# Loads, statistics and group order at the start, output groups in the middle, and the last tiles of a fused recurrent block and FFN on eight cores

## The diff under test

At the start two of the weight loads wait until the fourth and seventh piece of token load n = 1 have landed, the rest follow them, and the three groups of feature block 0 for the second token half come ahead of the block 1 groups; after the first group TensorE does the statistics of n = 1, and then the other 11 groups. The sum of squares becomes a column per 128 tokens (the squares are the stationary operand, one column of ones the moving one), so root and reciprocal work on 128x4; a product with the identity and four f32 matmuls with ones spread the result over all partitions into PSUM. The Newton step after the reciprocal is gone. The same work for n = 2, 3 moves to quartets 0, 1, 2, 4 and 8, 9, 10, 12. Six output groups instead of four begin on 14 tiles. In the last quarter of the last down projection each token tile takes its last two pairs together, and a root on a spare element stands ahead of the last LayerNorms.

```diff
-DIRECT = ((0, 0, PF), (0, 0, PZG), (0, 0, PZ), (1, 0, PF), (0, 1, PF), (0, 1, PZG), (0, 1, PZ), (1, 1, PF),
+DIRECT = ((0, 0, PF), (0, 0, PZG), (0, 0, PZ), (0, 1, PF), (0, 1, PZG), (0, 1, PZ), (1, 0, PF), (1, 1, PF),
           (1, 0, PZG), (1, 1, PZG), (1, 0, PZ), (1, 1, PZ))
...
             for i, (b, m) in enumerate(DIRECT_W):
+                if i in (1, 2):
+                    g.wait_ge(s_xs[1][3 if i == 1 else 6], 16)
...
                 for i in range(2):
-                    ins = t.matmul(psB[:, 0, :], one[:], sq[(8 * n + c) % 4][:, i, :],
-                                   start=(c == 0 and i == 0), stop=(c == 7 and i == 1))
+                    for j in range(4):
+                        ins = t.matmul(psB[:, 0, j:j + 1], sq[(8 * n + c) % 4][:, i, j * 128:(j + 1) * 128], one[:, 0:1],
+                                       start=(c == 0 and i == 0 and j == 0), stop=(c == 7 and i == 1),
+                                       skip_group_check=True)
                 ins.then_inc(s_ss, 1)
+
+            def spread(n):
+                t.wait_ge(s_rv, 3 * n + 3)
+                if n >= 1:
+                    t.wait_ge(s_xn, 16 * n)
+                for j in range(4):
+                    ins = t.matmul(psB[:, 1, j * 128:(j + 1) * 128], onef[:], dia[:, j, :], start=True, stop=True)
+                ins.then_inc(s_rb, 1)
...
-            for g in range(4):
-                direct(g)
+            spread(0)
+            direct(0)
             for c in range(8):
                 stat(1, c)
-            for g in range(4, ND):
+            spread(1)
+            for g in range(1, ND):
                 direct(g)
...
-                if q < 4:
-                    stat(2, 2 * q)
-                    stat(2, 2 * q + 1)
-                if 8 <= q < 12:
-                    stat(3, 2 * (q - 8))
-                    stat(3, 2 * (q - 8) + 1)
+                if q in (0, 1, 8, 9):
+                    for c in range(4):
+                        stat(2 if q < 2 else 3, 4 * (q % 2) + c)
+                if q in (3, 11):
+                    spread(2 if q == 3 else 3)
...
-            for dc in range(4):
-                out_part(0, dc, 0, 14)
+            for g in range(NB):
+                out_part(g // 4, g % 4, 0, 14)
             t.wait_ge(s_wo2, 32)
             t.wait_ge(s_gt, 4 * KP)
-            for dc in range(4):
-                out_part(0, dc, 14, 16)
+            for g in range(NB):
+                out_part(g // 4, g % 4, 14, KS)
...
+                    last = 2 if tc == 1 and dg == 3 else 0
+                    for p in range(8 - last):
                         t.wait_ge(s_of, off + 2 * KI + dg * 16 + 2 * p + 2)
                         for j in range(4):
+                            part(j, p)
+                    if last:
+                        t.wait_ge(s_of, off + 2 * KI + dg * 16 + 16)
+                        for j in range(4):
+                            part(j, 6)
+                            part(j, 7)
...
-                if q in (4, 12):
-                    root(2 if q == 4 else 3)
+                if q in (2, 10):
+                    root(2 if q == 2 else 3)
...
+            a.activation(warm[:], one[:, 0:1], AF.Sqrt)
...
-                v.tensor_scalar(var[:], psB[:, 0, :], 1.0 / D, EPS, ALU.mult, ALU.add).then_inc(s_rv, 1)
+                v.tensor_scalar(rst[:, 0, :], psB[:, 0, 0:4], 1.0 / D, EPS, ALU.mult, ALU.add).then_inc(s_rv, 1)
                 v.wait_ge(s_rt, n + 1)
-                v.reciprocal(rin[:], rin[:]).then_inc(s_rv, 1)
+                v.reciprocal(rst[:, 2, :], rst[:, 1, :]).then_inc(s_rv, 1)
+                if n >= 1:
+                    v.wait_ge(s_rb, n)
                 v.wait_ge(s_rv, b + 2)
-                v.scalar_tensor_tensor(nwt[:], rin[:], -0.5, rin[:], ALU.mult, ALU.mult).then_inc(s_rv, 1)
-                v.wait_ge(s_rv, b + 3)
-                v.tensor_mul(nwt[:], nwt[:], var[:]).then_inc(s_rv, 1)
-                v.wait_ge(s_rv, b + 4)
-                v.scalar_tensor_tensor(rin[:], nwt[:], 1.5, rin[:], ALU.add, ALU.mult).then_inc(s_rv, 1)
-                v.wait_ge(s_rv, b + 5)
+                v.tensor_mul(dia[:], idb[:].unsqueeze(1).broadcast_to([128, 4, 128]),
+                             rst[:, 2, :].unsqueeze(2).broadcast_to([128, 4, 128])).then_inc(s_rv, 1)
```

More of the change, by code:

```diff
@@ L199, in build_program @@
     sq = [at(f"sq{j}", [128, 2, 512], BF16, 104 + 2 * j) for j in range(4)]
-    var, rin, nwt = (at(n, [128, 512], F32, 96 + 2 * j) for j, n in enumerate(("var", "rin", "nwt")))
+    onef = at("onef", [128, 128], F32, 96)
+    dia = at("dia", [128, 4, 128], F32, 98)
+    rst = at("rst", [128, 3, 4], F32, 100)
     wo_a = at("wo_a", [128, 14, D], BF16, 0)
@@ L232, in build_program @@
     lst = at("lst", [128, 4, 4], F32, M + 1.6875)
+    warm = at("warm", [128, 1], F32, M + 1.75)
     psA = nc.alloc_psum_tensor("psA", [128, NB, 512], F32)
@@ L252, in build_program @@
     s_sq = sem("s_sq")
-    s_rt = sem("s_rt")
     s_cp = sem("s_cp")
@@ L259, in build_program @@
     s_vo = sem("s_vo")
+    s_rt = sem("s_rt")
+    s_rb = sem("s_rb")
     s_rv = sem("s_rv")
@@ L326, in _ @@
             g.memset(one[:], 1.0).then_inc(s_id, 1)
+            g.memset(onef[:], 1.0).then_inc(s_id, 1)
             g.wait_ge(s_xs[0][4], 16)
             for i, (b, m) in enumerate(DIRECT_W):
+                if i in (1, 2):
+                    g.wait_ge(s_xs[1][3 if i == 1 else 6], 16)
                 if i >= 4:
@@ L398, in stat @@
                 if c == 0 and n >= 1:
-                    t.wait_ge(s_rv, 5 * (n - 1) + 1)
+                    t.wait_ge(s_rv, 3 * (n - 1) + 1)
                 for i in range(2):
-                    ins = t.matmul(psB[:, 0, :], one[:], sq[(8 * n + c) % 4][:, i, :],
-                                   start=(c == 0 and i == 0), stop=(c == 7 and i == 1))
+                    for j in range(4):
+                        ins = t.matmul(psB[:, 0, j:j + 1], sq[(8 * n + c) % 4][:, i, j * 128:(j + 1) * 128], one[:, 0:1],
+                                       start=(c == 0 and i == 0 and j == 0), stop=(c == 7 and i == 1),
+                                       skip_group_check=True)
                 ins.then_inc(s_ss, 1)
+            def spread(n):
[5 more added lines that the diff above has]
+                ins.then_inc(s_rb, 1)
             def direct(g):
@@ L414, in direct @@
                 for k in range(16):
-                    if g in (0, 4):
+                    if g in (0, 3):
                         t.wait_ge(s_xn, 16 * h + k + 1)
@@ L419, in direct @@
                 ins.then_inc(s_mm, 1)
-            t.wait_ge(s_id, 1)
+            t.wait_ge(s_id, 2)
             for c in range(8):
                 stat(0, c)
-            for g in range(4):
-                direct(g)
+            spread(0)
+            direct(0)
             for c in range(8):
                 stat(1, c)
-            for g in range(4, ND):
+            spread(1)
+            for g in range(1, ND):
                 direct(g)
@@ L544, in _ @@
             t.wait_ge(s_gt, 4 * (KP - 1))
-            for dc in range(4):
-                out_part(0, dc, 0, 14)
+            for g in range(NB):
+                out_part(g // 4, g % 4, 0, 14)
             t.wait_ge(s_wo2, 32)
             t.wait_ge(s_gt, 4 * KP)
-            for dc in range(4):
-                out_part(0, dc, 14, 16)
+            for g in range(NB):
+                out_part(g // 4, g % 4, 14, KS)
             for tt in range(1, NTT):
                 for dc in range(4):
-                    out_part(tt, dc, 0, KS)
+                    if tt > 1 or dc >= 2:
+                        out_part(tt, dc, 0, KS)
                     if dc == 2:
@@ L573, in _, with part @@
                 for dg in range(4):
-                    for p in range(8):
+                    def part(j, p):
+                        g = g_dn(tc, dg, j)
+                        if p == 0:
+                            group_free(g)
+                        for i in range(8):
+                            k = p * 8 + i
+                            w = w_dn(tc, dg, 2 * p + i // 4)
+                            ins = t.matmul(psA[:, bank(g), :], hh[:, k, j * 128:(j + 1) * 128],
+                                           wd[w % NF][:, (i % 4) * 512:(i % 4 + 1) * 512], start=(k == 0), stop=(k == KI - 1))
+                        if p == 7:
+                            ins.then_inc(s_mm, 1)
+                        elif j == 3:
+                            ins.then_inc(s_pair, 1)
+                    last = 2 if tc == 1 and dg == 3 else 0
+                    for p in range(8 - last):
                         t.wait_ge(s_of, off + 2 * KI + dg * 16 + 2 * p + 2)
                         for j in range(4):
[L577 to L588, removed]
+                            part(j, p)
[4 more added lines that the diff above has]
+                            part(j, 7)
         @block.scalar
@@ L600, in root @@
             def root(n):
```

(52 more changed lines are left out.)

## The computation

```python
def _rmsnorm(x, w, eps):
    var = jnp.mean(jnp.square(x), axis=-1, keepdims=True)
    return x * jax.lax.rsqrt(var + eps) * w
...
xn = _rmsnorm(x, rms_w, EPS)
ga = jnp.einsum('btd,sd->bts', xn, Wga_w)
gb = jnp.einsum('btd,sd->bts', xn, Wgb_w)
out_gate = jax.nn.silu(ga) * gb
f = jax.nn.sigmoid(jnp.einsum('btd,sd->bts', xn, Wf_w) + Wf_b)
z = jnp.einsum('btd,sd->bts', xn, Wz_w) * jax.nn.sigmoid(jnp.einsum('btd,sd->bts', xn, Wzg_w))
h = _linear_scan(f.astype(jnp.bfloat16), z.astype(jnp.bfloat16))
gated = (out_gate.astype(jnp.bfloat16) * h).astype(jnp.float32)
y = jnp.einsum('bts,ds->btd', gated, Wout_w) + Wout_b
return y + residual
...
# FFN: weights are (int - 128) * scale per row, x is (4, 2048, 2048), I = 8192
h = jax.nn.silu(g) * u
return jnp.einsum('bsi,hi->bsh', h, Wd)
...
x = _layernorm(x + attn(x)); x = _layernorm(x + ffn(x))
```

## Baseline

| | |
|---|---|
| time, median of 3 | 2346.79 us |
| the profiled execution | 2363.05 us, span of its slowest core 2361.5 us (others from 2339.2) |
| TensorE busy | 2284.5 us (97%) |
| VectorE / ScalarE busy | 1104.6 us (47%) / 368.8 us (16%) |
| chain that ended last | TensorE 92%, VectorE 4%, DMA 1%, ScalarE 1% |
| granted TensorE clock, cores 0 to 3 / cores 4 to 7 (median) | 0.988 / 0.981 |
| 0 to 30 us, core 0 | TensorE busy 9.26 us, DMA share 0.92 |
| 60 to 110 us, core 0 | TensorE busy 41.12 us, clock 0.81, DMA share 0.42 |

### One profiled run, no edit

How to read it: one execution, slowest core, us unless ns; L and a number is a source line. 1 busy time by engine, 2 the same in 40 slices (tenths; PEclk the granted TensorE clock), 3 DMA queues, 4 the chain that set the end, 5 groups by cost and what they waited for, 6 DMA issues and landing times.

```text
span 2361.5 us, 29040 instructions; the slowest of 8 cores (2339.2 to 2361.5 us)
## 1 busy us (share of the span) xinstructions
PE 2284.5 (97%) x10456; PEld 1024.3 (43%) x10456; DVE 1104.6 (47%) x1649; ACT 368.8 (16%) x520; POOL 312.9 (13%) x533
## 2 busy tenths in 40 slices
PE   5899989999999998999999999999999999999996
PEld 1344434444444444444444444444444444444442
DVE  3657788666666665742323232333433232323333
ACT  3123322222222220011010100000130101000001
POOL 0000000011110110011111111111111111111110
PEclk7788999999999999999999999999999999999998
DMA  9346544566666643234444444444554444444443
GB/s 251 54 72 131 102 72 83 91 104 104 103 106 108 108 82 133 90 134 152 156 151 157 151 152 143 150 154 155 176 205 152 152 152 152 156 147 143 160 144 141
DMA packets 85241, 314.47 MB, mean 133 GB/s; under 512 B 10096, under 2 KB 10096, under 8 KB 83824
## 3 DMA queue, kind: packets, MB, share of 16 engines
q0 software_dynamic: 76032, 276.86, 44.2%
q1 hardware_dynamic: 9072, 35.77, 4.4%
HBM read 279.04 MB, written 8.39 MB: 122 GB/s over the span
## 4 chain that ended last, share of the span: by engine, by line
PE 92%; DVE 4%; issue 1%; DMA 1%; ACT 1%; SPq 0%; DVEq 0%; ACTq 0%
PE psA L567 37%; PE psA L433 29%; PE psA L583 19%; PE psA L537 4%; PE psA L418 3%; DVE hj L766 1%; DMA ut<-x_own 1%; DVE rin L729 1%; DMA idb<-ident_bf 1%; PE psB L401 0%; PE psB L520 0%; DVE xq L747 0%; DVE z_sb L798 0%; DVE tB L826 0%; DVE wc L760 0%
## 5 line engine op out<-in xcount | busy, mean ns | idle before, releaser
L433 PE MATMUL psA<-xq,wc 128*128 128x512 bf16 x2440 | 560.9, 386 | 10.7 <-ACT tB L646 9.8
L433 PEld LDWEIGHTS psA<-xq,wc 128*128 128x128 bf16 x2440 | 241.4, 99 | 310.3 <-issue 53.8
L950 DVE TENSOR_SCALAR wb<-wb 128x2048 bf16<-128x2048 bf16 x256 | 178.0, 698 | 392.3 <-DMA wb<-wgu 202.5
L583 PE MATMUL psA<-wb,hh 128*128 128x512 bf16 x1344 | 293.7, 379 | 2.6 <-DVE hh L988 2.6
L710 ACT ACTIVATE gas<-psA,gscv 128x512 f32<-128x512 f32 x128 | 88.1, 688 | 964.4 <-PE psA L567 964.4
L433 PE MATMUL psA<-xq,wb 128*128 128x512 bf16 x976 | 235.8, 386 | 0.0
L988 DVE SCALAR_TENSOR_TENSOR hh<-psA,uscv,gas 128x512 bf16<-128x512 f32 x128 | 96.0, 750 | 280.6 <-PE psA L567 267.5
L583 PEld LDWEIGHTS psA<-wb,hh 128*128 128x128 bf16 x1344 | 131.3, 98 | 161.6 <-issue 3.5
L950 DVE TENSOR_SCALAR wf<-wf 128x2048 bf16<-128x2048 bf16 x128 | 89.0, 699 | 207.5 <-DMA wf<-wgu 107.0
L380 POOL DMA_DIRECT2D wb<-wgu x172 | 109.7, 639 | 459.6 <-PE psA L567 443.6
L567 PE MATMUL psA<-xln_b,wb 128*128 128x512 bf16 x688 | 162.5, 379 | 0.0
(11 more groups left out here) (92 smaller groups left out, 1871.8 us busy)
## 6 DMA issues: line engine op xcount, KB each, us to landing
wb<-wgu POOLq DMA_DIRECT2D x172, 512.0 KB, 3.5
wf<-wgu POOLq DMA_DIRECT2D x84, 512.0 KB, 3.5
wb<-wdn POOLq DMA_DIRECT2D x84, 512.0 KB, 3.7
wf<-wdn POOLq DMA_DIRECT2D x44, 512.0 KB, 3.6
wb<-wf POOLq DMA_DIRECT2D x32, 512.0 KB, 8.1
wb<-wzg POOLq DMA_DIRECT2D x32, 512.0 KB, 7.6
wb<-wz POOLq DMA_DIRECT2D x32, 512.0 KB, 7.8
xs<-x_pre_fm SPq DMA_DIRECT2D x16, 512.0 KB, 14.2
```

The lines of the kernel that those rows point to most:

```text
L433: ins = t.matmul(psA[:, bank, :], w(k), x[:, k, :], start=(first and k == 0), stop=(k == 7), skip_group_check=True)
L583: ins = t.matmul(psA[:, bank(g), :], hh[:, k, j * 128:(j + 1) * 128], wd[w % NF][:, (i % 4) * 512:(i % 4 + 1) * 512], start=(k == 0), stop ...
L950: v.tensor_scalar(wf[w % NF][:], wf[w % NF][:], -128.0, None, ALU.add).then_inc(s_of, 1)
```

## Timing with the edit

Change in run time: -1.8%.

The changed kernel takes 2307.21 us, median of 4 runs, against 2347.07 us for the kernel before beside it: ratio 0.9822, 95% interval 0.9807 to 0.9836, or 39.9 us less. Run once more later, it took 2306.76 us against 2346.16 us for the kernel before beside it (ratio 0.9827, 0.9814 to 0.9840).

A forecast was written before the change was run, and what follows sets the result against it. TensorE, busy for 97% of the span, was taken to set the time. Start 16.5, middle 6 and end 6.6 us less, with 3 us more for spreading and squares, gave 26 us off: 2321 us, range 2311 to 2332.

The forecast's parts named there:

- the middle term: Quartets between direct groups and output projection: 6 us less from ScalarE's square root, 3 us more for spreading matmuls and squares.
- the late root: Quartets: ScalarE's square root leaves TensorE one wait of 8.2 us; moved earlier and shorter, it should lose 6 us.
- the spreading matmuls and the bunched squares: Quartets: spreading matmuls and squares in bunches of four were to cost perhaps 3 us.
- the single wait of 8.2 us: Quartets: TensorE's one wait from ScalarE's late square root, of which 6 us was to go.
- The start: Up to the end of the direct groups: 91 us instead of 108.66 us, 16 to 17 us less.
- 3.7 us off each of the two chains: Start: four-column statistics take some 3.7 us off each statistics chain of about 7.4 us.
- 7 us hidden: Start: the second half's normalisation runs beside two groups that already have their inputs, hiding about 7 us.
- 2 us of slow clock: Start: fewer slow-clock matmuls in the direct groups, perhaps 2 us less.
- The fear that weights held back would arrive late: Direct groups: late weights make TensorE wait over 30 us, bunched squares stall first products, 2356 us; slower given 0.03.
- The six begun output groups: Before the first transposes: they buy nothing; the 8.3 us wait hangs on the residual's load and first LayerNorm.
- The end: Last token tiles: tile 0 finishes 5.3 us earlier and the 1.28 us table load leaves VectorE's chain, together 6.6 us.

## Looking back

### Why the prediction was wrong in size, and where

The forecast was 2321 us with a range of 2311 to 2332 us; the kernel takes 2307.21 us. The direction was right, the gain was 39.9 us instead of 26 us, and 12.5 us of the 13.9 us that were missed lie in one stage, the quartets.

- **The main cause of the outcome: VectorE's statistics chain became short, and TensorE no longer waits for it, at the start or in the quartets (the product blocks between the direct groups and the output projection).** The column statistics alone (sums of squares as one column per 128 tokens, root and reciprocal on 128x4), with every order and place as before, took the kernel from 2346.43 to 2328.17 us, 18.3 us. With unused work of the old length put back on VectorE for the two later token loads, the quartets went back from 749.8 us to 761.5 us (762.9 us before), so there it is the length of this chain that counts. The rest comes from the new load and group order (8.9 us alone), from the new places in the quartets (about 5 us alone) and from the end (5.8 us when it was taken back).
- **The step that failed was the middle term, 6 us less for the late root and 3 us more for the spreading matmuls and the bunched squares, 3 us net.** On core 2 the quartets took 15.5 us less. Three things make this up. The waits for ScalarE's copy fell from 12.8 to 2.2 us, 10.6 us instead of 6: I took the single wait of 8.2 us as the whole and left 2 us of it standing, though the row itself gave 9.8 us in four waits on the core that I read (core 5), and cores whose clock was 1.00 in the first quartets had 12.8 us in five. On core 5 the clock was 0.81 there, and a wait of 3.00 us that core 2 has at quartet 5 does not appear. Behind the longest wait the granted clock was 0.50 (1.2 GHz), and 16 matmuls took 6.11 us instead of 3.61 us: 2.5 us without a price in the sum. And the sums of squares cost TensorE less, not more: four wide matmuls held up the products for 0.87 us eight times (7.0 us), 32 one-column matmuls for 0.80 us four times (3.2 us), and the two spreads 0.89 us each (1.8 us), 2.0 us less in all. 10.6 + 2.5 + 2.0 is 15.1 us of the 15.5 us. The bunched squares of ScalarE made no wait above 0.9 us.
- **The place of the root was given credit that belongs mostly to its length.** I said that "moved earlier and shorter" it would lose 6 us. The places alone, with the long chain, gave 5.0 us in the quartets and left a wait of 3.47 us; the short chain alone gave 13.2 us; both together 15.5 us, so they overlap.
- **The start was right in sum, in part by luck.** My terms (3.7 us off each of the two chains, 7 us hidden, 2 us of slow clock) add up to 16.4 us; the 91 us that I named for the end of the direct groups would have been 17.7 us less than the 108.66 us of core 5. Measured on core 2: 17.8 us (85.18 instead of 103.01 us). The new load and group order alone gave 10.8 us there, the column statistics alone 9.7 us. The order alone left 1.49 us of the 9.67 us wait, the column statistics alone left waits of 3.17 and 1.00 us: both work on the same wait. From its first operation to the first normalisation, the first chain takes 3.84 us (21.54 to 25.38 us) instead of 7.4 us, as forecast; but the second took 8.7 us before and not 7.4 us, and takes 3.94 us now, 4.7 us less instead of 3.7 us. The 2 us of slow clock did not come. Before, the clock was 0.50 from 61 to 81 us, but 16 of those matmuls were paced by the normalisation anyway, so it cost little: 128 matmuls took 36.55 us, and 16 paced ones of 10.7 us plus 112 at 0.216 us would be 34.9 us, 1.6 us less. Now 176 matmuls take some 40 us (from about 45.1 to 85.18 us), where 0.216 us each would be 38.0 us: the slow ones still cost 2 us.
- **The fear that weights held back would arrive late was unfounded.** In the direct groups of the changed kernel TensorE waited for the first weight tile only, at most 4.0 us (core 7), and never for the tiles that were held back.
- **The six begun output groups bought nothing, as forecast.** With four groups instead of six the kernel took 2306.72 us against 2306.76 us beside it, and the wait of about 8 us at the first transposes stayed: it ends with the first LayerNorm. On core 2 of the changed kernel VectorE waited 14.5 us for the residual's load just ahead of that LayerNorm's work.
- **The end was right, a little too large.** Forecast 6.6 us, measured 5.8 us between last matmul and end on core 2 (20.0 to 14.2 us), and 5.8 us of the kernel's time when the old end was put back. Tile 0 was taken up 5.2 us sooner against the last matmul, as 32 matmuls in 7.07 us had it. The table load of 1.28 us left the chain of tile 0, but that tile then took 4.88 us instead of 5.82 us, 0.9 us less. The Trainium skill, "ScalarE: Activation LUTs", section "What ACT_TABLE_LOAD costs", puts the load itself at about 1283 ns, and the trace's 1.28 us agrees.
- **The range was too narrow at its low end.** With the waits of an undisturbed core, their clock and the cheap sums, the same argument would have given 2346.8 - 16.5 - 15.1 - 6.6 = 2309 us, still outside the range of 2311 to 2332 us.

### What to carry to other kernels

A short chain on an engine that is idle half the time can still hold up the bottleneck through a third engine: follow what stands in program order behind it. Here VectorE's chain (8.5 us from its first operation to its last, 273.87 to 282.41 us on core 2) stood before the piece that ScalarE had to take first, that piece before ScalarE's copy, and the copy before TensorE's product. Add up all waits of one kind on an undisturbed core rather than take the longest of the slowest core, and add the slow matmuls behind each long wait. Two changes that attack the same wait must not be added: the new order and the shorter chain gave 10.8 and 9.7 us alone, but 17.8 us together.

### What the runs showed that I had not expected

- Matmuls with one moving column are as cheap as 25 ns apiece even though each has its own 128x128 weights: 32 of them held up the products for 0.80 us. The Trainium skill, "TensorE: Matmul & The Clock Gate", section "Wait — 56ns, not 53.3ns?", puts the smallest distance from one matmul's start to the next at about 25 ns; this trace agrees.
- Four f32 matmuls of 128 columns appear as 8 records and take 1.05 us in the quartets, at a clock of 1.00, and 2.04 us at the start, where the matmuls behind the second four run at half rate.
- The column of the granted clock can be wrong at the start of a trace. On core 2 of the changed kernel it reads 1.00 throughout from 36 to 56 us, yet the 9 matmuls from 45.57 us took 3.94 us, about 0.43 us from one to the next, which is twice the 0.216 us of full clock. The durations, not the column, tell that core 2 ran at half rate until 49 us. On core 0 the column reads 0.50 from 36 to 47 us and 1.00 from 48 us on, and that core ended its direct groups 1.3 us earlier (83.89 us).
- Behind the wait of 6 to 8 us at the first transposes the clock does not always come back to 1.00. In the kernel whose VectorE chain was made long again with unused work, core 0 was back at 1.00 within 15 us, while core 2, with nearly the same wait (6.03 us against 5.91 us), went back to 0.90 and then to 0.81 for 150 us of uninterrupted matmuls (14 of them in 3.85 us instead of 3.19 us). Core 2 ended 27.8 us after core 0:

```profile
890.00:900.00 10.00, 10.00 (x43) 4.33 (x42) 8.35 (x14) 0.20 (x1) 0.00 (x0) 0.90 0.00 0
900.00:1000.00 100.00, 100.00 (x454) 45.13 (x453) 60.14 (x96) 7.15 (x11) 0.00 (x0) 0.81 0.19 64
1000.00:1050.00 50.00, 50.00 (x205) 21.30 (x203) 16.10 (x28) 6.63 (x9) 6.87 (x13) 0.81 0.39 137
...
1060.00:1070.00 10.00, 10.00 (x48) 4.58 (x47) 2.83 (x4) 1.37 (x2) 1.99 (x3) 1.00 0.48 156
```

  On one chip, cores ended late in pairs like this in two kernels, the one with the unused work and the changed kernel with four output groups, while the undisturbed runs of the kernel before beside them had no such pair. On another chip the kernel with four output groups ran without it. But the same 0.81 stands in the profiled execution of the kernel before, and at other places: on cores 4 and 5 through most of 82 to 205 us, in the direct groups and the first quartets, and on cores 6 and 7 from 2300 to 2320 us, in the last down projection. Cores 4 and 5 have spans of 2356.8 and 2361.5 us there, cores 0 to 3 of 2339.2 to 2343.7 us. So the low clock is not tied to one stage, and at these two places it has nothing to do with the first transposes or with how many output groups are begun. The kernel with six groups was not run beside those two on that chip, so whether it would have escaped there is not shown. What sets the low clock off stays open.
